# Sharing out the query rotation and the combination of chunks in an attention stage

**Profiler page.** The page is one execution under the profiler, slowest core; times in us unless marked ns, Lnnn a source line. Parts: engine busy times, 40 slices in busy tenths (PEclk is TensorE's granted clock), DMA queues, the critical chain, the costliest instruction groups (busy, mean ns, idle before and its releaser), DMA issues.

```text
span 2604.4 us, 38955 instructions; the slowest of 8 cores (2585.8 to 2604.4 us)
## 1 busy us (share of the span) xinstructions
PE 2402.8 (92%) x12994; PEld 1166.3 (45%) x12994; DVE 986.5 (38%) x2581; ACT 946.4 (36%) x1066; POOL 613.6 (24%) x602
## 2 busy tenths in 40 slices
PE   3568999999999569999999999999999898999999
PEld 2444444444444224455445454444444344444444
DVE  5561111111113348888888888401010052222222
ACT  3432322222222215555555555443333232322221
POOL 0021544444442211111111111344444221000000
PEclk8789999999999779999999999999999999999999
DMA  6943655555575853333333333577777885766763
GB/s 213 291 139 117 224 174 173 176 174 171 170 238 172 264 162 98 98 98 99 103 101 103 100 98 98 186 270 254 227 232 232 265 287 165 248 225 212 227 222 111
DMA packets 115762, 469.90 MB, mean 180 GB/s; under 512 B 13680, under 2 KB 13936, under 8 KB 78192
## 3 DMA queue, kind: packets, MB, share of 16 engines
q1 hardware_dynamic: 97648, 408.69, 51.0%
q0 software_dynamic: 17920, 58.73, 5.7%
HBM read 408.65 MB, written 58.72 MB: 179 GB/s over the span
## 4 chain that ended last, share of the span: by engine, by line
PE 59%; DVE 16%; DVEq 9%; DMA 6%; issue 6%; ACT 2%; SPq 1%; POOL 0%; ACTq 0%; POOLq 0%
PE PS L1302 54%; DVEq L1153 5%; DVE arena L1156 3%; DVE arena L1162 3%; DVEq L1161 2%; DVE arena L1084 2%; DVE arena L1154 2%; DVE arena L1158 2%; PE PS L1274 1%; PE PS L1314 1%; DMA arena<-wo 1%; DMA arena<-wb 1%; DMA arena<-x1h 1%; ACT arena L722 1%; ACT arena L706 1%
## 5 line engine op out<-in xcount | busy, mean ns | idle before, releaser
L1302 PE MATMUL PS<-arena 128*128 128x512 bf16 x7104 | 1571.6, 381 | 10.8 <-DVE arena L1018 2.8
L1302 PEld LDWEIGHTS PS<-arena 128*128 128x128 bf16 x7104 | 696.6, 98 | 854.8 <-issue 26.3
L706 ACT ACTIVATE arena<-arena 128x2048 bf16<-128x2048 f32 (+1 forms) x268 | 449.1, 1697 | 495.3 <-PE PS L1302 232.4
L1465 PE MATMUL PS<-arena 128*128 128x512 bf16 x2048 | 555.9, 380 | 0.0
L858 ACT ACTIVATE arena<-PS 128x512 bf16<-128x512 f32 x384 | 228.9, 597 | 298.2 <-PE PS L1484 294.7
L749 ACT ACTIVATE arena<-arena 128x512 f32<-128x512 f32 x145 | 90.5, 628 | 601.9 <-DVE arena L1012 400.6
L1012 DVE SCALAR_TENSOR_TENSOR arena<-PS,arena 128x512 f32<-128x512 f32 x96 | 71.9, 750 | 554.5 <-PE PS L1314 547.1
L1465 PEld LDWEIGHTS PS<-arena 128*128 128x128 bf16 x2048 | 187.9, 98 | 141.6 <-issue 2.8
L650 POOL TENSOR_TENSOR arena<-arena 128x512 bf16<-128x512 f32 x64 | 80.9, 1264 | 611.4 <-DVE arena L1086 611.4
L606 POOL TENSOR_TENSOR arena<-arena 128x512 f32<-128x512 f32 x145 | 184.2, 1270 | 56.6 <-ACT arena L749 56.5
L1010 DVE TENSOR_TENSOR arena<-PS,arena 128x512 f32<-128x512 f32 x64 | 44.2, 691 | 384.4 <-PE PS L1302 368.9
(11 more groups left out here) (118 smaller groups left out, 1351.0 us busy)
## 6 DMA issues: line engine op xcount, KB each, us to landing
arena<-wb SPq DMA_DIRECT2D x128, 1024.0 KB, 7.9
arena<-wq SPq DMA_DIRECT2D x64, 1024.0 KB, 6.3
arena<-wo SPq DMA_DIRECT2D x64, 1024.0 KB, 7.3
arena<-xp SPq DMA_DIRECT2D x24, 1024.0 KB, 12.4
arena<-xr SPq DMA_DIRECT2D x96, 256.0 KB, 2.8
x1h<-arena POOLq DMA_DIRECT2D x96, 256.0 KB, 3.6
arena<-x1h SPq DMA_DIRECT2D x48, 512.0 KB, 8.9
arena<-x1h SPq DMA_DIRECT2D x64, 256.0 KB, 2.9
```

Of the source, the lines that this page charges most:

```text
L706: a.activation(dst[:, 16 - n:16, :], src[:, 16 - n:16, :], ACT.Copy).then_inc(*up("cast", m))
L1302: mm = pe.matmul(b, w[:, c, :], xct[:, c, :], start=(c == 0), stop=(stop and c == NC - 1))
L1465: mm = pe.matmul(bank(u % 2), w[:, c, :], xc[hf][:, c, :], start=(c == 0), stop=(c == NC - 1))
```

**Timings so far.**

| | before |
|---|---|
| time, median of 3 | 2599.16 us (2597.71 to 2645.56) |
| profiled execution | 2605.93 us |
| its span, slowest of 8 cores | 2604.4 us |
| granted TensorE clock, slowest core | 0.968 |
| busy over the span: PE, DVE, ACT, POOL | 92%, 38%, 36%, 24% |
| busy of 100 us of attention (1460 to 1560): PE, DVE, ACT, POOL | 95.57, 83.81, 55.23, 12.64 us |
| granted TensorE clock in these 100 us | 1.00 |

**Computes.**

```python
Qr = Q * cos + _rotate_half(Q) * sin        # _rotate_half(x) = concat([-x[h:], x[:h]])
Kr = K * cos + _rotate_half(K) * sin
for i in range(0, S, half):                 # half = 256, window = 512
    scores = einsum('bhqd,bkd->bhqk', Qw, Kw) * scale
    attn = sigmoid(scores)
    attn = attn / sum(attn, axis=-1)
    wout = einsum('bhqk,bkd->bhqd', attn, Vw)
    ...
    blended = (1.0 - alpha) * out[:, :, i:oe] + alpha * wout[:, :, :oe - i]
```

**Modification.** The product with the sines leaves VectorE: ScalarE copies the two halves of a projection, exchanged, from PSUM to SBUF, and GpSimdE multiplies them by the sines in place and then adds. `combine` takes two chunks in one call. Scores, weightings and transposes are placed behind other projection matmuls, and TensorE waits for the copies before it writes their PSUM bank again.

```diff
-    usm = [att.f32(8) for _ in range(2)]
+    usm = [att.f32(16) for _ in range(2)]
...
-    SC_AT = [13, 15, 18, 23, 26, 29]
+    SC_AT = [16, 18, 20, 23, 26, 29]
...
-    AV_AT = {0: 0, 4: 1, 16: 2, 21: 3}
+    AV_AT = {3: 0, 5: 1, 17: 2, 19: 3}
...
         for u in range(NU):
+            q.wait_ge(*at("qshift", u))
+            if u == 0:
+                q.wait_ge(*at("tables", (1, 1)))
+            q.tensor_tensor(rt2[u % 2], rt2[u % 2], tab[u % 2][1], ALU.mult).then_inc(*up("qmul", u))
+            q.wait_ge(*at("qmul", u))
             q.wait_ge(*at("rope", u))
             if u >= 2:
                 q.wait_ge(*at("sig", (u - 2, 5)))
             q.tensor_tensor(qrb[u % 2], rt1[u % 2], rt2[u % 2], ALU.add).then_inc(*up("qadd", u))
...
+        def qshift(u):
+
+            a.wait_ge(*at("rope", u))
+            if u >= 2:
+                a.wait_ge(*at("qadd", u - 2))
+            a.activation(rt2[u % 2][0:64], bank(u % 2)[64:128], ACT.Copy)
+            a.activation(rt2[u % 2][64:128], bank(u % 2)[0:64], ACT.Copy).then_inc(*up("qshift", u))
+
         for u in range(NU):
+            qshift(u)
             if u < NU - 1:
                 cast(TQ + 2 + u // 2, u % 2, parts=2)
...
-            rotate(bank(j), tab[j], rt1[j], rt2[j]).then_inc(*up("rope", u))
+            v.tensor_tensor(rt1[j], bank(j), tab[j][0], ALU.mult).then_inc(*up("rope", u))
 
         def combine(u, p):
-            U = bank(5 + p % 2)
-            j = p % 2
-            sm = usm[j]
-            s0 = U[:, 128:129]
-            win = bass.AP(s0.tensor, s0.offset, [s0.ap[0], (130, 2), (130, 2)])
+
+            sm = usm[p // 2]
+            s0 = bank(5)[:, 128:129]
+            win = bass.AP(s0.tensor, s0.offset, [s0.ap[0], (512, 2), (130, 2), (130, 2)])
             Q = (u % 2) * 4 + p
-            ob = obf[(u % 2) * 4 + p]
-            v.wait_ge(*at("mav", (u, p)))
-            v.reduce_sum(sm[:, 0:2], win, axis=AX.X)
+            v.wait_ge(*at("mav", (u, p + 1)))
+            v.reduce_sum(resh(sm[:, 0:4], (2, 2)), win, axis=AX.X)
             v.drain()
-            v.reciprocal(sm[:, 2:4], sm[:, 0:2])
+            v.reciprocal(sm[:, 4:8], sm[:, 0:4])
             v.drain()
-            v.tensor_tensor(sm[:, 4:6], sm[:, 2:4], a01[:, 2 * Q:2 * Q + 2], ALU.mult)
+            v.tensor_tensor(sm[:, 8:12], sm[:, 4:8], a01[:, 2 * Q:2 * Q + 4], ALU.mult)
             v.drain()
-            v.tensor_tensor(sm[:, 6:7], sm[:, 4:5], sm[:, 5:6], ALU.add)
-            r1, r2 = utm[2 * j], utm[2 * j + 1]
-            v.tensor_scalar(r1, U[:, 0:128], sm[:, 4:5], None, ALU.mult)
+            v.tensor_tensor(sm[:, 12:14], resh(sm[:, 8:12], (2, 2))[:, :, 0], resh(sm[:, 8:12], (2, 2))[:, :, 1],
+                            ALU.add)
+            for i in range(2):
+                v.tensor_scalar(utm[2 * i], bank(5 + i)[:, 0:128], sm[:, 8 + 2 * i:9 + 2 * i], None, ALU.mult)
             v.drain()
-            v.scalar_tensor_tensor(r2, U[:, 130:258], sm[:, 6:7], r1, ALU.mult, ALU.add)
+            for i in range(2):
+                v.scalar_tensor_tensor(utm[2 * i + 1], bank(5 + i)[:, 130:258], sm[:, 12 + i:13 + i], utm[2 * i],
+                                       ALU.mult, ALU.add)
             v.drain()
             if u >= 2 and p == 0:
                 v.wait_ge(*at("mtr", u - 2))
-            v.scalar_tensor_tensor(ob, U[:, 260:388], sm[:, 5:6], r2,
-                                   ALU.mult, ALU.add).then_inc(*up("comb", (u, p)))
+            for i in range(2):
+                v.scalar_tensor_tensor(obf[(u % 2) * 4 + p + i], bank(5 + i)[:, 260:388],
+                                       sm[:, 9 + 2 * i:10 + 2 * i], utm[2 * i + 1],
+                                       ALU.mult, ALU.add).then_inc(*up("comb", (u, p + i)))
...
             if u >= 1:
-                for p in range(4):
-                    combine(u - 1, p)
+                combine(u - 1, 0)
+                combine(u - 1, 2)
...
                 pe.wait_ge(*at("rope", u - 2))
+                pe.wait_ge(*at("qshift", u - 2))
...
-                if u >= 2 and c == 2:
+                if u >= 2 and c == 6:
                     otrans(u - 2)
...
             pe.wait_ge(*at("rope", u - 2 if t == 1 else u - 1))
+            pe.wait_ge(*at("qshift", u - 2 if t == 1 else u - 1))
```

More of the change, by code:

```diff
@@ L191, in program @@
              "sq", "meanback", "varback", "ln", "rs1", "tables", "kvhalf", "krope", "vmul", "vdone",
-             "mkv", "mvt", "c1v", "c1p", "mq", "rope", "qadd", "msc", "sig", "mav", "comb", "mtr", "ocopy",
+             "mkv", "mvt", "c1v", "c1p", "mq", "rope", "qshift", "qmul", "qadd", "msc", "sig", "mav", "comb", "mtr", "ocopy",
              "c2v", "c2p"]
```

**Outcome.** Run time stayed within half a per cent, up by 0.38%.

| | before | after |
|---|---|---|
| median of 6 runs | 2600.01 us | 2607.51 us |
| ratio to before (95% interval) | | 1.0038 (1.0019 to 1.0056) |
| span of the profiled execution | 2604.4 us | 2606.1 us |
| busy of 100 us of attention (1460 to 1560): PE, DVE, ACT, POOL | 95.57, 83.81, 55.23, 12.64 us | 91.84, 59.69, 67.70, 24.71 us |
| one unit of the attention stage | 10.68 us | 10.83 us |

The change made the kernel a little slower. Executions in which the cores of a die ran at a lower clock than the rest are left out of the ratio. The last row is the mean distance between the starts of GpSimdE's sums over 55 units: from 1012.26 to 1599.57 us before, from 1017.93 to 1613.51 us after. 63 units times 0.15 us are 9.5 us, close to the measured 0.38% (9.9 us).

The account below looks back on a forecast made before the run. VectorE was taken to hold TensorE's slack of about 0.95 us per attention unit; after the change stalls of 0.8 remain, so 64 x 0.1 is about 6 us gained: 2594 us, range 2560 to 2665.

Parts of the forecast that it names:

- TensorE's columns alone: Attention unit of 10.70 us: 23,088 columns at 0.216 us per 512 take TensorE 9.74 us; VectorE holds the slack.
- A small VectorE product is held: Combining the first pair: a VectorE product within SBUF stretches to 0.98 us until GpSimd's operation ends; one expected held.
- The strongest way to slower: Second GpSimd operation also holds the small addition; weighting waits 1.2 us more each unit, about 2670 us (over 2% slower: 0.22).
- The score can start 5.25 us after the projection: Query's way: cosines until 0.85, copies 2.2, GpSimd sum 5.1, score 5.25; TensorE arrives at 4.65, waits about 0.6 us.
- The late pair: First pair's combining, with six 0.35 us operations and one held product, ends about 0.2 us late for the next weighting.
- 0.95 us: TensorE's slack per attention unit, some 60 us in all, held by VectorE; stalls of 0.8 were expected to remain.

**Why the prediction was wrong.**

The forecast was 2594 us, a gain of 6 us; the kernel became 0.38% slower, about 10 us. The measured 2607.5 us lie within the stated range of 2560 to 2665, but the time moved the other way. The main cause is this: the change frees TensorE from VectorE's pace, but ties it instead to two ways that start at the end of each projection and reach TensorE about 1 us late, at almost the same place. One is the query's: VectorE, two ScalarE copies, GpSimdE's product and sum, then the first score, which started 5.58 us after the projection where TensorE was ready at 4.60. The other is that of the first pair of chunks: its small product is held by GpSimdE for 1.05 us, and TensorE's third weighting of values, which waits until that pair's first chunk has freed its PSUM bank, could start only at about 5.9 us, where it is due at 5.02 if nothing waits ahead of it. With GpSimdE's product left out the ratio to before stayed at 1.0041; with one operand of the small product put into PSUM, so that nothing holds it, at 1.0034; and with both edits it fell to 0.9808, at 9.92 us a unit instead of 10.83.

- *TensorE's columns alone take 9.74 us of a unit's 10.7, and VectorE held the rest.* Right but for 0.09 us, told below: before, VectorE waited for no other engine from 1300 to 1600 us; after, its busy time fell from 83.81 to 59.69 of 100 us, and with both ways shortened a unit came to 9.92 us.
- *A small VectorE product is held until GpSimdE's operation ends, the sum behind it is not.* Right: the product of the first pair took 1.05 us, the sum 0.16 us in the gap between the two GpSimdE operations. The strongest way to slower, in which the sum too is held and the time is 2670 us, did not happen. The Trainium skill, "SBUF — State Buffer", section "Who interferes with whom", says that a VectorE instruction with two SBUF inputs contends with a GpSimdE one that reads SBUF. By its section "Summary: rules for kernel authors", the second of them to issue blocks until the first finishes. The traces agree: the product ended with GpSimdE's operation (1504.95 and 1504.94 us), and with one operand in PSUM it took 0.16 us during such an operation.
- *The score can start 5.25 us after the projection and waits 0.6 us.* This is the step that failed, by its size: it took 5.58 us, and TensorE waited 0.98. The product with cosines ended at 1.03 us instead of 0.85, because VectorE started 0.34 us behind the projection's last input. The two copies took the 1.35 us forecast and ended at 2.38. GpSimdE's two operations, with 0.27 us of waiting for its own product between them, ended at 5.33, 0.05 us more than forecast, and the score came 0.25 us behind that instead of 0.15. TensorE was also ready 0.05 us earlier (4.60 instead of 4.65): 0.18 + 0.05 + 0.10 + 0.05 are the 0.38 us missed, most of it in hand-overs that were counted too short.
- *The late pair adds 0.2 us to the wait at the score, 0.8 in all, so 0.1 of 0.95 us are gained.* The pair came nearly as forecast, about 0.87 us late, but in most units it added nothing, since the 0.98 us at the score cover it: taking the hold away alone left the unit at 10.83 us. And the 0.95 us hold 0.09 us that are no wait: six 130-column matmuls take 0.35 us (1496.34 to 1496.69) where the rate of 0.216 us for 512 columns gives 0.33, four times in a unit. So a unit takes 9.74 + 0.09 + 0.98 = 10.81 us, as most do (10.83 in the mean), against 10.68 before, and a gain of 0.1 us a unit became a loss of 0.15, or 9.5 us in 63 units. Had the score waited only 0.6 us, the pair's 0.87 would by my estimate from these numbers have left 9.74 + 0.09 + 0.87 = 10.70 us, no gain either.

The rotation that left VectorE is not needed for the loss: with it put back alone, pairs and positions kept, the ratio was 1.0036, now with the whole wait at the weighting. With it back and the small product no longer held the ratio was 0.9873. Pairing halves the small operations but makes the first chunk ready only after two chunks have been worked on and after a product that GpSimdE holds. How much the pairing alone, or the positions of scores and weightings alone, cost was not tried.

**What to carry to other kernels.**

When work moves off an engine that sets the pace, write down the way of each result to the next consumer with every hand-over in it, and compare its end with the moment at which the consumer arrives; the relieved engine's busy share does not tell it. Where two such ways end near each other, shortening one alone shows nothing (1.0041 and 1.0034 here), and only the run with both (0.9808) shows what was lost. Look at which small operations an engine does while a neighbour runs long ones: one of four columns took 0.9 us longer here, and where it came last, freeing it gave 0.7 us a unit (10.83 to 10.12).

**What the runs showed of the hardware.**

- The 128x4 product on VectorE took 0.97 to 1.17 us in the units shown, with both operands in SBUF while GpSimdE worked. It took 0.16 us with GpSimdE idle (the second pair, 1509.46), and 0.16 us with one operand in PSUM at the same place in the unit.
- GpSimdE started its sum 0.27 us after its own product when it waited for it by a semaphore. TensorE started a score 0.25 us behind GpSimdE's sum, ScalarE its first copy 0.15 us behind VectorE, GpSimdE 0.14 us behind ScalarE's second copy, and VectorE 0.34 us behind the projection's last input by the rate of the matmuls. Together these are 1.15 us of the 5.58 us way.
